# Preparation, weight split and tables at the edges between expert stages and mixers

**Trace summary.** One profiled execution on the slowest core, in us unless ns is written; L12 is line 12 of the kernel. 1 busy time (PEld: TensorE's weight loads), 2 busy tenths in 40 slices (PEclk: granted clock), 3 DMA queues, 4 the chain that ended last, 5 costly groups with the idle time before them and its releaser, 6 DMA issues.

```text
span 825.6 us, 28109 instructions
## 1 busy us (share of the span) xinstructions
PE 747.5 (91%) x10887; PEld 609.0 (74%) x10887; DVE 545.4 (66%) x1570; ACT 448.1 (54%) x817; POOL 559.7 (68%) x889
## 2 busy tenths in 40 slices
PE   3897777899899999799987999999799998999996
PEld 2666666677688888768876788888778876888886
DVE  6787677797556666646683466667777772666654
ACT  3674755576554545367773645554455655554441
POOL 5675545453778788667853687888576674888765
PEclk9897798899999999979998999999978999999999
DMA  6710000022211010000021111110000010111030
GB/s 151 151 14 18 1 1 2 3 51 62 67 42 31 29 49 12 2 1 1 0 49 30 30 31 31 44 43 2 2 2 1 1 41 19 47 44 29 29 89 21
DMA packets 39515, 26.24 MB, mean 32 GB/s; under 512 B 27500, under 2 KB 32349, under 8 KB 39413
## 3 DMA queue, kind: packets, MB, share of 16 engines
q1 hardware_dynamic: 38444, 24.46, 11.9%
q10 hardware_dynamic: 968, 0.38, 0.2%
HBM read 7.92 MB, written 1.57 MB: 11 GB/s over the span
## 4 chain that ended last, share of the span: by engine, by line
PE 70%; DVE 10%; POOL 9%; issue 6%; ACT 4%; POOLq 0%; DVEq 0%; ACTq 0%
PE PS L1817 22%; PE PS L1789 9%; PE PS L1790 8%; PE PS L1793 4%; PE PS L1499 3%; PE PS L1893 3%; PE PS L1906 2%; PE PS L1561 2%; PE PS L1926 2%; POOL rs L501 2%; PE PS L1936 2%; PE PS L1917 2%; POOL H L558 2%; DVE X L1295 1%; PE PS L1612 1%
## 5 line engine op out<-in xcount | busy, mean ns | idle before, releaser
L772 ACT ACTIVATE H<-PS,B 128x512 f32<-128x512 f32 x288 | 175.3, 689 | 162.2 <-PE PS L1793 162.2
L1817 PEld LDWEIGHTS PS<-M,H 128*64 128x64 f32 x4608 | 192.4, 137 | 21.7 <-issue 12.8
L1817 PE MATMUL PS<-M,H 128*64 128x96 f32 x4608 | 205.2, 248 | 1.8 <-DVE X L1295 1.8
L1295 DVE SCALAR_TENSOR_TENSOR X<-PS,G,X 128x96 f32<-128x96 f32 (+1 forms) x384 | 121.7, 317 | 124.6 <-PE PS L1817 114.0
L497 POOL TENSOR_TENSOR XN<-X,mean 128x384 f32<-128x384 f32 x56 | 47.3, 846 | 48.4 <-PE PS L1499 48.2
L1789 PE MATMUL PS<-XH,M1h 128*128 128x512 f32 x192 | 77.9, 406 | 0.0
L1790 PE MATMUL PS<-FHL,M1l 128*128 128x512 f32 x192 | 76.2, 397 | 0.0
L523 POOL TENSOR_TENSOR PF<-G,B 128x1536 f32<-128x1536 f32 x24 | 66.2, 2757 | 10.2 <-DVE G L1286 10.2
L487 POOL TENSOR_TENSOR msum<-stats 128x4 f32<-128x4 f32 (+1 forms) x61 | 16.2, 266 | 82.9 <-DVE stats L964 70.0
L531 POOL TENSOR_TENSOR ex<-euler,dl 128x16 f32<-128x16 f32 x24 | 69.8, 2910 | 0.4 <-DVE dl L1259 0.2
L501 POOL TENSOR_TENSOR rs<-ve,half 128x4 f32<-128x4 f32 (+1 forms) x61 | 65.9, 1081 | 4.8
(11 more groups left out here) (253 smaller groups left out, 1652.5 us busy)
## 6 DMA issues: line engine op xcount, KB each, us to landing
FHL<-XH SPq DMA_DIRECT2D x36, 192.0 KB, 2.5
FHL<-XL SPq DMA_DIRECT2D x36, 64.0 KB, 2.1
X<-XH SPq DMA_DIRECT2D x12, 192.0 KB, 2.5
raw<-L_ffn_w SPq DMA_DIRECT2D x3, 576.0 KB, 5.0
M<-L_ffn_w SPq DMA_DIRECT2D x3, 576.0 KB, 5.3
XH<-XL SPq DMA_DIRECT2D x24, 64.0 KB, 1.9
out<-X SPq DMA_DIRECT2D x8, 192.0 KB, 2.4
X<-x SPq DMA_DIRECT2D x3, 384.0 KB, 6.3
```

Of the source, the lines that this page charges most:

```text
L772: act.activation(H[p][:, c, :], bank(UB[c]), ACT.Gelu, bias=B1[e][:, c:c + 1]).then_inc(gelu_a, 1)
L1295: ins = dve.scalar_tensor_tensor(xt(g, t), bank(4 + t % 2)[:, e * C:(e + 1) * C], G[:, t, e:e + 1], xt(g, t), ALU.mult, ALU.add)
L1817: ins = pe.matmul(Y[rows, x * C:(x + 1) * C], H[p][:, j, t * P + rows.start:t * P + rows.stop], M2[e][:, j, :], start=c == 0, stop=c == CH ...
```

**Starting point.**

- median of three runs: 828.82 us
- profiled execution, its own time: 827.48 us
- its span in the profile: 825.6 us
- TensorE matmul (PE) busy: 747.5 us, 91%
- VectorE (DVE) busy: 545.4 us, 66%
- ScalarE (ACT) busy: 448.1 us, 54%
- GpSimd (POOL) busy: 559.7 us, 68%
- chain that ended last: PE 70%, DVE 10%, POOL 9%, issue 6%, ACT 4%
- mean granted TensorE clock: 0.946 of full

**Task.**

```python
# L1_ffn and L2_ffn: 4 experts, the best 2 of each token
probs = softmax(x @ gate_w + gate_b)
masked = probs * top2_mask / (sum + 1e-9)
h = gelu(x @ w1[e] + b1[e]); y = h @ w2[e] + b2[e]
out = sum_e masked[e] * y[e]
# L2_conv
h = star_scale * relu(x @ w_pw1) ** 2 + star_bias
xf = rfft2(h); o1 = relu(block_mlp1(xf)); o2 = softshrink(block_mlp2(o1))
out = (irfft2(o2) + h) @ w_pw2
# L3_conv
pooled = x.mean(axis=(1, 2))
routeing = softmax((mlp_scale * relu(pooled @ fc1_w) ** 2 + mlp_bias) @ fc2_w, over nf = 4)
xf = rfft2(act1_scale * relu(x @ pwconv1_w) ** 2 + act1_bias)
wc = bicubic(complex_weights)              # (16, 9, nf), complex
weight = einsum('bfc,hwf->bhwc', routeing, wc)
out = irfft2(xf * weight) @ pwconv2_w
# each: x = x + layer(layernorm(x))
```

**Patch.**

- In the closing turn GpSimd runs the preparation of group 2 after the products with the biases (GB) and ahead of the last addition to X; its walks over the mixers start at turn 0.
- VectorE's split of the complex weights is cut in two: the high part (two copies) runs after routing_star, the low part (a subtraction) before routing_norm; before, both stood at the end of the closing turn.
- ScalarE copies each turned routing table ahead of the transform of one image, in turns; TensorE turns the tables ahead of the forward transform.
- In the third mixer TensorE waits for the split weights just before their first use, and its first projection waits for the last combine and no longer for the transforms' copies.

```diff
--- before.py
+++ after.py
@@ -530,6 +530,8 @@
                         pool.wait_ge(gate_v, NGV * (b + 1) + 4)
                         pool.tensor_tensor(ex[:, :, :].rearrange("p t e -> p (t e)"), euler[:],
                                            dl[:, :, :].rearrange("p t e -> p (t e)"), ALU.pow).then_inc(gexp_p, 1)
+                    if closing(g, phase):
+                        prep(phase, k, GROUPS + 2)
                     if has(g, 0):
                         pool.wait_ge(gb_p, n + 3)
                         pool.wait_ge(comb_v, 4 * b + 4)
@@ -594,9 +596,9 @@
             attention(2, 1)
             pool.wait_ge(wmoe, 16 * 15)
             moe(3, 2, 0)
-            mixer_walk(pool, mixer2, -1)
+            mixer_walk(pool, mixer2, 0)
             moe(5, 4, 1)
-            mixer_walk(pool, mixer3, -1)
+            mixer_walk(pool, mixer3, 0)
             moe(7, 6, 2)
 
 
@@ -795,10 +797,9 @@
                         mix_star(-1, 0)
                         mix_star(-1, 1)
                         routing_exp(0, 4)
-                        mix_image(-1, 1, 0)
-                        mix_image(-1, 1, 1)
                         for i in range(2):
                             routing_hi(i, i)
+                            mix_image(-1, 1, i)
                 moe_walk(act, body)
 
             def mix_relu(kc, k, g):
@@ -1307,6 +1308,7 @@
                         combine(b, g, 0)
                         if phase == 5:
                             routing_star(0, 4)
+                            complex_high()
                         combine(b, g, 1)
                         prep_stats(m + 3, 2 + GROUPS, None, xu[phase])
                         if phase == 5:
@@ -1314,13 +1316,13 @@
                         for i in range(2):
                             mix_halves(0 if phase == 3 else 1, -1, i)
                         if phase == 5:
+                            complex_low()
                             routing_norm(0, 4)
                         combine(b, g, 2)
                         combine(b, g, 3)
                         if phase == 5:
                             for i in range(2):
                                 routing_out(i, i)
-                            complex_weights()
                         return
                     if has(g, 3, 2, PREPS[phase]):
                         prep_stats(m + 3, g + 3, xu[phase - 1], xu[phase])
@@ -1416,11 +1418,13 @@
                 dve.tensor_tensor(RT[p][32:32 + NF, :, :].rearrange("p q c -> p (q c)"), bank(route_bank(i), 4 * C, NF),
                                   RT[p][0:NF, :, :].rearrange("p q c -> p (q c)").bitcast(F32), ALU.subtract).then_inc(rt_x, 1)
 
-            def complex_weights():
+            def complex_high():
                 dve.wait_ge(cw_a, 4)
                 for row in (0, 32):
                     ins = dve.tensor_copy(CWS[row:row + NF, :], CW[:])
                 ins.then_inc(cw_v, 1)
+
+            def complex_low():
                 dve.wait_ge(cw_v, 1)
                 dve.tensor_tensor(CWS[64:64 + NF, :], CW[:], CWS[0:NF, :].bitcast(F32), ALU.subtract).then_inc(cw_v, 1)
 
@@ -1837,9 +1841,9 @@
                             route_logits(0, 4)
                         down(b, g, p, 2)
                         down(b, g, p, 3)
-                        mix_dft(0 if phase == 3 else 1, -1)
                         if phase == 5:
                             route_turn(0, 4)
+                        mix_dft(0 if phase == 3 else 1, -1)
                         return
                     if has(g, 1):
                         pe.wait_ge(lo_v, m + 2)
@@ -2002,7 +2006,6 @@
             mixer_walk(pe, mixer2, 0)
             pe.wait_ge(split_v, 14)
             moe(5, 4, 1, IB[0])
-            pe.wait_ge(cw_v, 2)
 
             def mixer3(g, p):
 
@@ -2010,12 +2013,14 @@
                     for n in order:
                         pe.matmul(bank(WB[n], 8 * HF, C), RT[p][:, BY_IMAGE[n], :], CWS[:], start=True, stop=True).then_inc(w_pe, 1)
                 if has(g, 1):
-                    if has(g, 0):
-                        pe.wait_ge(xf_a, 32 + 4 * g + 4)
                     if isinstance(g, int) and g == 0:
                         pe.wait_ge(comb_v, 8 * GROUPS)
+                    elif has(g, 0):
+                        pe.wait_ge(xf_a, 32 + 4 * g + 4)
                     mix_h(1, 5, g, p)
                 if has(g, 0):
+                    if isinstance(g, int) and g == 0:
+                        pe.wait_ge(cw_v, 2)
                     pe.wait_ge(rt_x, 2 if isinstance(g, int) and g == 0 else g + 1)
                     pe.wait_ge(xf_a, 32 + 4 * g + 4)
                     after(pe, prod_v, 8 * g)
```

**Effect.** Change in run time: -1.3%.

The changed kernel takes 817.8 us, the median of four runs (811.7 to 819.7), against 828.8 us before; the ratio is 0.987, with a 95% interval of 0.983 to 0.992. The predicted 818 us and the direction were met.

A forecast was written before the change was run, and what follows sets the result against it. At the handovers from expert stages to mixers TensorE bounds the kernel until it stops for other engines. First handover 7.5 plus second 4 gives 11.5 us saved, taken a little down: 818 us, range 811.5 to 824.5.

The forecast's parts named there:

- First edge: Handover to the second mixer: normalising group 2 before the addition to X removes TensorE's idle time and slow clock; 7.5 us.
- the low clock behind it: After the first handover's 4.34 us stop the granted clock was 0.50; without the stop, 3 to 4 us come back.
- So the gain stays: After the handovers both mixers run at about 11 us a group with TensorE nearly full, so no gain is lost.
- Second edge: Handover to the third mixer: projection starts near 593 instead of 596.0 us; 3 us, plus 1 to 2 for the clock.
- the split's move ahead of the combines: Third mixer's handover: split (0.90 and 0.68 us) goes first, combines slip about 1.6 us, projection waits for them alone; 3 us.
- The clock's share here: Behind the stop at the third mixer's handover the clock was 0.55; 1 to 2 us were expected back.
- The way to the other side: GpSimd's work beside VectorE's combines slows both, low clock returns at a worse place: about 832 us; chance of slower 0.04.

**Why the prediction was right.**

**The main cause.** GpSimd's preparation of group 2, moved ahead of its last addition to X, fills the hole in which GpSimd waited for VectorE's combines, and TensorE no longer stops 4.3 us for that group. At the edge to the second mixer this shortens turn 0 (from the projection that opens it to that of turn 1) from 17.9 to 10.5 us. With this preparation put back at that edge alone, the kernel took 822.7 us instead of 817.8; with the preparations at both edges as the only edit of the kernel before, it took 820.1 us, 6.5 less than before.

**First edge, predicted 7.5 us.** The prediction took 4.3 us for the stop and 3 to 4 us for the low clock behind it. Measured were 7.4. The preparation took 5.0 us in the hole and not 4.5, so TensorE still waited 0.2 us for it. That the clock is a cost of its own was shown by filling the stop with 18 useless products while GpSimd stayed late: turn 0 then took 14.7 us and not 18.0, the granted clock 1.00 and not 0.72. 3.4 us are the clock's, 4.1 the stop's. The prediction's reading that 16 products take 2.1 us at the full clock was slightly off, for the products it timed at 4.2 us took 2.2. The Trainium skill, page "TensorE: Matmul & The Clock Gate", Part 1, says that the array's clock falls to half after idleness and comes back after sustained work. The trace agrees: these products took 4.21 us at a granted clock of 0.50 behind a stop of 4.3 us, and 2.21 us without it, at 1.00.

**"So the gain stays", nearly.** The prediction let nothing be lost later in the second mixer. 0.8 us is given back at its end, where TensorE is not full and waits for VectorE (from the transposes of turn 6 to those of turn 7 12.0 us before, 12.9 after). With the preparation put back it is 12.1 again; but with the preparation back and the stop filled it is 12.9. So the loss goes with the clock that stayed high, not with GpSimd's move.

**Second edge, predicted 4 us, measured 3.5, for partly wrong reasons.** Measured is when turn 1 of the third mixer starts, counted from the projection that TensorE does for this mixer in the closing turn, the last of the expert layer; two more traces with the same program at this edge give 3.4 and 2.2, while the first product of tables and weights comes 3.3 us earlier in all three. Three steps of the prediction failed, and that their sum came near is luck.

- It gave the gain to the split's move ahead of the combines, and named the moved wait only as what followed from it. With the split put back to the end the kernel took 814.1 us (ratio 0.986, and 0.987 for the change), and the first product started 0.3 us earlier. What removes the stop is that TensorE awaits the split at its first use and no longer before the projection, which does not read it. That was worth 2.1 us at the first product (18.5 to 16.4 us behind the closing turn's projection), and the tables' copies between the two transforms another 1.2 (to 15.2).
- It took 0.90 us for the split's copies, as the trace of before had them. They took 2.36 us in their new place beside GpSimd. The last combine slipped by 2.4 us and not by 1.6, and the projection gained 2.4 us and not 3. With the split put back the last combine still slipped by 0.6 us: VectorE's last small step of the tables then took 0.84 us beside GpSimd's moved preparation, and 0.21 before.
- It left GpSimd out of this edge's sum. With the preparation put back there alone, the kernel took 821.8 us, TensorE stopped for 3.5 us, and turn 1 began 5.5 us later than in the changed kernel. Once the projection comes earlier, GpSimd is the last. The two parts need each other: with the preparations alone the stop for the split stayed at 4.1 us, and with the rest alone a stop for GpSimd of 3.5 us took its place.

The clock's share here, predicted 1 to 2 us, came to 1.1 in the pair of traces (turn 0 of 12.2 and 11.1 us, at a granted clock of 0.58 and 0.85), but one of the further traces has 12.4 us, so it is not shown.

**The total.** The traces account for 9.8 us, the medians for 11.0. The changed kernel's four runs lie between 811.7 and 819.7 us, so that 817.8 fell within 0.2 us of the predicted 818 is chance; the first edge, which carries most of it, was predicted by the right mechanism.

**The way to the other side.** The prediction feared that GpSimd's moved work beside VectorE's combines would slow both and bring the low clock at a worse place, about 832 us. The combines were not slowed: eight took 2.65 us at both edges, before and after. Other small operations were: 0.5 us in GpSimd's preparation at the first edge, and 1.5 us in VectorE's copies, which had themselves been moved beside GpSimd's older work. That is far from the 14 us that 832 would have needed. The low clock did come again at the second edge, later and for less of the time.

**What to carry to other kernels.**

Look for the engine that sits in a hole waiting for its last small task while its next task is already fed: swapping the two costs nothing when nobody waits for the small one. Here the addition slipped by 1.3 us and nobody waited for it. A stop of the matrix engine can cost more than its length, here 4.1 us of stop and 3.4 us of slow products behind it. Put a wait where its data is first read before moving the producer, and recompute who is last after each move: at the second edge two moves that gained nothing alone (turn 1 began 1.0 and 2.0 us later) brought it 3.5 us forward together, 2.2 to 3.5 in three traces.

**What the runs showed of the hardware that was not expected.**

**VectorE held by GpSimd.** The two copies of 4x512 elements took 408 and 1,942 ns in the changed kernel, and 417 and 465 ns before. GpSimd's large operations beside them, and VectorE's scaling of a 24x4 tile just ahead of them (timelines of the changed kernel, engine POOL, then DVE):

```profile
574.54 2.76 POOL L523 TENSOR_TENSOR PF<-G,B 128x1536 f32<-128x1536 f32 x1 [2.37 <-DVE G L1287]
577.37 1.94 POOL L526 TENSOR_TENSOR PF<-PF 128x768 f32<-128x768 f32 x1
579.39 1.07 POOL L528 TENSOR_TENSOR PF<-PF 128x384 f32<-128x384 f32 x1
```

```profile
575.79 1.53 DVE L1394 TENSOR_SCALAR hh<-hq,msb 24x4 f32<-24x4 f32 x1
```

The scaling of 24x4 elements takes 1.53 us and ends at 577.32, where GpSimd's product of 2.76 us ends at 577.30. The two copies end at 579.59, and GpSimd's next sum ends at 579.31. With the split put back to the end of the turn the same copies, with GpSimd idle, took 0.84 us together. The Trainium skill, page "GPSIMD Engine Reference", section Specifications, says that GpSimd's SBUF interfaces are shared with VectorE, and that VectorE instructions in a two-port mode or with two SBUF inputs contend for them. The trace agrees that they disturb each other: in these cases a small VectorE instruction, whatever its own size, ended within 0.3 us of GpSimd's large one. Which mode these instructions ran in, no run shows. Combines were not held: four beside GpSimd's 2.76 us product took 1.38 us, and eight with GpSimd idle took 2.65 in the kernel before. They read PSUM, one SBUF tile and a weight per token.

**The low clock moves.** Four stretches of the changed kernel's third mixer, in which TensorE was busy nearly all the time from 594 on:

```profile
590.00:594.00 4.00, 1.68 (x9) 1.20 (x10) 3.98 (x11) 2.58 (x6) 3.66 (x12) 0.93 0.00 0
594.00:598.00 4.00, 3.84 (x25) 3.31 (x23) 3.10 (x6) 1.18 (x2) 3.84 (x7) 0.65 0.00 0
598.00:602.00 4.00, 4.00 (x29) 3.24 (x28) 3.08 (x14) 2.62 (x6) 1.16 (x4) 0.78 0.02 4
602.00:606.00 4.00, 4.00 (x41) 3.41 (x41) 2.93 (x8) 1.73 (x5) 3.70 (x13) 0.79 0.01 4
```

The clock is 0.65 to 0.79, a mean over time at the full clock (2.4 GHz) and at half of it (1.2 GHz), behind a stretch in which TensorE was busy for 1.68 of 4 us, with several short stops. From turn 1 on, this mixer's turns took between 9.9 and 13.2 us in the traces of eight kernels that are alike there, and the five turns 1 to 5 together between 52.7 and 57.0 us. Runs of one kernel differed by up to 10 us (816.0 to 825.9 with the preparations alone). So changes under 3 us could be read only from the traces, and there only up to where the clock first falls.
